# Skip term, scan 4 and a convolution moved in a batched Mamba and mixture-of-experts kernel

### What does this kernel compute?

```python
def _L0_attn_ref(hidden_states, ...):
    xz = hidden_states @ in_proj_w.T
    x, z = jnp.split(xz, 2, axis=-1)
    x_conv = lax.conv_general_dilated(x_t, conv_w, ..., padding=[(d_conv - 1, 0)], ...) + conv_b[None, :, None]
    x_bld = jax.nn.silu(x_conv).transpose(0, 2, 1)
    dt, Bm, Cm = jnp.split(x_bld @ x_proj_w.T, [dt_rank, dt_rank + n], axis=-1)
    delta = jax.nn.softplus(dt @ dt_w.T + dt_b)
    A = -jnp.exp(A_log)
    def step(h, inp):
        d_t, u_t, b_t, c_t = inp
        dA = jnp.exp(d_t[..., None] * A)
        h = h * dA + (d_t * u_t)[..., None] * b_t[:, None, :]
        y_t = jnp.einsum('bdn,bn->bd', h, c_t)
        return (h, y_t)
    ...
    y = ys.transpose(1, 0, 2) + x_bld * D        # skip term: x_bld * D
    y = y * jax.nn.silu(z)
    return y @ out_proj_w.T

def _L0_ffn_ref(hidden, ...):
    weights = ...                                # top 2 of 8 experts by softmax
    h1 = gelu(flat @ rw1 + rb1)                  # and a shared expert
    mixed = jnp.einsum('ted,te->td', expert_out, weights)
    return shared_out + mixed

h = _layernorm(x) * (1 + ca) + sa
x = x + ga * _L0_attn_ref(h, ...)
h = _layernorm(x) * (1 + cb) + sb
x = x + gb * _L0_ffn_ref(h, ...)
```

### What was edited?

Five moves; the arithmetic is the same.

- The skip term of every batch but the first is computed on ScalarE between weighted copies 2 and 3 of the experts, and no longer behind the last one.
- For batch 0 it stands in the head, behind the logarithm and a load of the exponential's table, and goes into gT_mix in place of skip.
- The semaphore of the decays is two, one for each parity of the batch.
- On VectorE scan 4 stands in front of split_h2 and logits.
- On TensorE state sum 12 leaves the end of its slot; it stands in the next slot behind the first half of the convolution. State sum 13 follows the second half, x_proj stands in front of state sum 15.

```diff
-        decay_done = sem("decay_done")
+        decay_done = [sem(f"decay_done{p}") for p in range(2)]
...
+        def skip_rows(b):
+
+            return gT_mix[:, :].rearrange("p (q t) -> p q t", q=Q) if b.i == 0 else skip
+
...
                         last = nc.tensor.matmul(Y[q][:, t * P:(t + 1) * P],
-                                                skip[:, q, t * P:(t + 1) * P], ident[:, :],
+                                                skip_rows(b)[:, q, t * P:(t + 1) * P],
+                                                ident[:, :],
                                                 start=(t == 0), stop=False, is_transpose=True,
                                                 skip_group_check=True)
...
                 if n:
                     conv_in(n, 0)
                 if a:
+                    y_add(a, UN - 4)
+                if n:
+                    conv_in(n, 1)
+                if a:
                     y_add(a, UN - 3)
-                if n:
-                    conv_in(n, 1)
-                if a:
                     y_add(a, UN - 2)
+                if n:
+                    x_proj(n)
+                if a:
                     y_add(a, UN - 1)
-                if n:
-                    x_proj(n)
                 if a:
                     g_transpose(a, n)
...
-                    if b:
+                    if b and u < UN - 3:
                         y_add(b, u - 1)
...
-                last.then_inc(decay_done, 1)
+                last.then_inc(decay_done[b.p], 1)
...
             def skip_term(n):
 
-                act.wait_ge(delta_done, Q * n.i + Q)
+                if n.i > 0:
+                    act.wait_ge(delta_done, Q * n.i + Q)
                 for q in range(Q):
                     act.wait_ge(xb_done, Q * n.i + q + 1)
-                    nc.scalar.activation(skip[:, q, :], du[:, n.p, q, :], ACT.Identity,
+                    nc.scalar.activation(skip_rows(n)[:, q, :], du[:, n.p, q, :], ACT.Identity,
...
                 if n:
                     softplus_log(n)
+                if n and n.i == 0:
+                    load_exp_table(n)
+                    skip_term(n)
                 if b:
                     decays(b, AHEAD + 2)
                 for j in range(DOWNS - 1):
                     if b:
                         decays(b, AHEAD + 3 + j)
+                    if n and n.i > 0 and j == 3:
+                        skip_term(n)
                     if n and j in (4, 5):
                         decays(n, j - 4)
...
                 if n:
-                    skip_term(n)
                     for u in range(3, AHEAD):
                         decays(n, u)
...
             def scan(b, u):
-                dve.wait_ge(decay_done, units_after(b, u))
+                dve.wait_ge(decay_done[b.p], (b.i // 2) * UN + u + 1)
...
                 if b:
                     scan_input(b, 4)
+                    scan(b, 4)
                 if a:
                     split_h2(a)
                     logits(a)
                 if b:
-                    scan(b, 4)
                     scan_input(b, 5)
                     scan(b, 5)
```

More of the change, by code:

```diff
@@ L659, in slots @@
                 if a:
-                    y_add(a, UN - 3)
+                    y_add(a, UN - 4)
                 if n:
@@ L663, in slots @@
                 if a:
+                    y_add(a, UN - 3)
                     y_add(a, UN - 2)
-                    y_add(a, UN - 1)
                 if n:
                     x_proj(n)
+                if a:
+                    y_add(a, UN - 1)
                 if a:
```

### What did one profiled run look like?

How to read it: one execution, slowest core, us unless ns; L and a number is a source line. 1 busy time by engine, 2 the same in 40 slices (tenths; PEclk the granted TensorE clock), 3 DMA queues, 4 the chain that set the end, 5 groups by cost and what they waited for, 6 DMA issues and landing times.

```text
span 759.5 us, 9754 instructions
## 1 busy us (share of the span) xinstructions
PE 625.6 (82%) x3662; PEld 490.2 (65%) x3662; DVE 589.6 (78%) x669; ACT 497.0 (65%) x893; POOL 322.5 (42%) x172
## 2 busy tenths in 40 slices
PE   6547369997899969996999969996999758996897
PEld 4214245877477945885577936795487747795776
DVE  4477999796989969896989788996988699794300
ACT  3557643899278954898288945897289904871363
POOL 1025455353644635443543545443534464563000
PEclk9868559999799989998899989997999957997599
DMA  6503334133431325123421423231422343210000
GB/s 199 224 1 128 110 139 169 57 110 113 138 129 57 112 81 186 55 112 112 154 113 55 157 90 134 80 123 76 148 105 95 128 138 112 81 46 15 0 1 15
DMA packets 26369, 77.80 MB, mean 102 GB/s; under 512 B 2817, under 2 KB 17234, under 8 KB 18130
## 3 DMA queue, kind: packets, MB, share of 16 engines
q1 hardware_dynamic: 25842, 76.75, 27.9%
q10 hardware_dynamic: 480, 0.43, 0.2%
HBM read 74.55 MB, written 2.62 MB: 102 GB/s over the span
## 4 chain that ended last, share of the span: by engine, by line
PE 58%; ACT 23%; DVE 9%; issue 5%; POOL 3%; DMA 1%; POOLq 0%; DVEq 0%; ACTq 0%
PE psum L477 11%; PE psum L633 11%; PE psum L504 8%; ACT decay L774 6%; ACT gT_mix L869 4%; PE psum L601 4%; DVE state L1076 3%; PE psum L602 3%; PE psum L603 3%; POOL state L403 3%; ACT h L903 3%; DVE psum L1067 3%; PE psum L643 2%; PE psum L549 2%; PE psum L528 2%
## 5 line engine op out<-in xcount | busy, mean ns | idle before, releaser
L403 POOL TENSOR_TENSOR state<-state,bc 128x1024 f32<-128x1024 f32 x128 | 302.4, 2363 | 355.8 <-DVE psum L1067 354.8
L1076 DVE TENSOR_TENSOR_SCAN state<-decay,psum 128x1024 f32<-128x1024 f32 x128 | 292.2, 2283 | 19.5 <-PE psum L477 4.2
L477 PE MATMUL psum<-ident,state 128*128 128x128 f32 x1024 | 149.3, 296 | 73.2 <-POOL state L403 73.2
L477 PEld LDWEIGHTS psum<-ident,state 128*128 128x128 f32 x1024 | 129.2, 153 | 94.9 <-POOL state L403 81.3
L774 ACT ACTIVATE decay<-delta,a_neg 128x511 f32<-128x511 f32 x256 | 167.1, 728 | 30.7 <-DVE state L1076 28.5
L1067 DVE TENSOR_TENSOR psum<-bc,du 128x1024 f32<-128x1024 f32 x128 | 157.6, 1231 | 5.0 <-DVE state L1076 0.5
L633 PE MATMUL psum<-down_w,h 128*128 128x128 f32 x1024 | 125.3, 276 | 0.0
L633 PEld LDWEIGHTS psum<-down_w,h 128*128 128x128 f32 x1024 | 119.2, 192 | 6.1 <-issue 6.1
L903 ACT ACTIVATE h<-psum,vec 128x512 f32<-128x512 f32 x144 | 97.0, 688 | 15.6 <-PE psum L603 14.2
L869 ACT ACTIVATE gT_mix<-psum,w 128x128 f32<-128x128 f32 x256 | 74.0, 387 | 25.0 <-PE psum L643 17.6
L504 PE MATMUL psum<-h_sb,conv_in_wT 128*128 128x512 f32 x128 | 66.5, 671 | 17.0 <-ACT z_silu L813 17.0
(11 more groups left out here) (137 smaller groups left out, 633.1 us busy)
## 6 DMA issues: line engine op xcount, KB each, us to landing
bc<-bc_rows SPq DMA_DIRECT2D x64, 1024.0 KB, 4.7
x_sb<-_attn_hidden_states_dram SPq DMA_DIRECT2D x9, 256.0 KB, 2.8
out_dram<-out_sb SPq DMA_DIRECT2D x8, 256.0 KB, 2.4
x<-_attn_hidden_states_dram SPq DMA_DIRECT2D x7, 256.0 KB, 3.1
h<-in_L_ffn_rw_dram SPq DMA_DIRECT2D x1, 1024.0 KB
bc_rows<-rows SPq DMA_DIRECT2D x8, 64.0 KB, 1.6
h<-in_L_wmod_dram ACTq DMA_DIRECT2D x1, 384.0 KB
h<-in_L_attn_in_proj_w_dram SPq DMA_DIRECT2D x1, 256.0 KB, 4.4
```

What stands on the lines that cost most here:

```text
L403: pool.tensor_tensor(state[:, u % STATE_RING, :, :], state[:, u % STATE_RING, :, :], bc[:, pair % BC_RING, 1, first:first + NU, :], ALU.mu ...
L477: last = nc.tensor.matmul(Y[q][:, t * P:(t + 1) * P], state[:, u % STATE_RING, s, t * P:(t + 1) * P], ident[:, :], start=False, stop=(u in ...
L1076: nc.vector.tensor_tensor_scan(state[:, u % STATE_RING, :, :].rearrange("p n t -> p (n t)"), decay[:, u % DECAY_RING, :, :].rearrange("p n ...
```

### How fast was the old version?

| | us |
|---|---|
| median of 3 runs | 754.61 |
| lowest, highest | 753.71, 760.47 |
| the profiled execution | 761.24 |
| its span in the profile | 759.5 |
| TensorE busy | 625.6 (82%) |
| VectorE busy | 589.6 (78%) |
| ScalarE busy | 497.0 (65%) |
| GpSimd busy | 322.5 (42%) |

### Did it help?

New time over old: 0.9534, so faster.

| | before | after |
|---|---|---|
| median us | 755.97 (4 runs) | 720.16 (4 runs) |
| lowest, highest | 753.71, 760.47 | 719.46, 725.36 |
| profiled execution, its span | 761.24, 759.5 | 720.62, 718.9 |

The ratio after/before is 0.9534, 95% interval [0.9469, 0.9599]. Forecast were 721 us, range 711 to 734.

What follows compares the result with a forecast made beforehand. VectorE was taken to set the pace, held up by ScalarE. Six batches at 5.1 us give 31 us, 32 with the start, perhaps 2 more from gate waits and clock: 754.6 - 33.6 = 721 us, range 711 to 734.

Steps and rivals of the forecast that it cites:

- du no longer waits: VectorE, product du: seven waits for the skip term, 39.6 us, 5.71 us in the batch shown; du finds it done.
- The copies end later: ScalarE, weighted copies: 1.32 us of skip term go where 0.73 us was idle; copies end about 0.6 us later.
- Scan 4 is worth nothing: VectorE ahead of the split: scan 4 fills the 1.82 us wait, lost again at the logarithm; nothing counted, 0.2 us lost.
- The split was forecast to start about 0.5 us later: VectorE, split of h behind scan 4: starts about 0.5 us later, and the logarithm follows it.
- the 2 us that a warmer clock might give: Whole kernel: shrinking gate waits and a warmer clock after the lost idle time may give 2 us more.
- 0.3 us for the gate: VectorE at the gate, per batch: a further 0.3 us may be lost.
- Six batches at 5.1 us, 31 us: Six steady batches: each gains 5.6 - 0.5 = 5.1 us, 31 us in all.
- 1 us at the start: Start of the kernel: z_silu comes only about 1.3 us earlier, taking the sum from 31 to 32 us.
- The head keeps little of its 5.8 us: First batch: du comes 5.8 us earlier, but scan 4 waits for TensorE's first state sum, only about 1.3 us earlier.
- TensorE's new order moves nothing by itself: TensorE: output transposes and convolution fill the 6.98 us gap; alone doesn't move VectorE, keeps projection, gate, residual off its path.
- The way to 765 us: Opposite outcome: copies, not du, set the batch; 1.3 and 0.5 us added in six batches; slower by over 1%: 0.02.

### Why was the prediction right, and where its steps missed?

The forecast was 721 us (711 to 734), measured were 720.16 us against 755.97, ratio 0.9534 [0.9469, 0.9599]. The main cause of the gain is the skip term of batches 1 to 7 on ScalarE: moved between the weighted copies. With this move alone the kernel took 724.02 us, ratio 0.9526 [0.9476, 0.9576]; with only this move undone it took 750.55 us, ratio 0.9882 [0.9824, 0.994], and VectorE waited 5.4 to 6.0 us for it in six batches again.

- **du no longer waits.** The step said that six steady waits of about 5.6 us ahead of du (the product delta * x on VectorE, which waits for the skip term) vanish, because delta was ready long before and ScalarE had room in front of a weighted copy. This held: 5.4 to 5.7 us of idle time ahead of du became none, in every batch.
- **The copies end later.** Expected were 0.6 us for ScalarE's weighted copies of expert outputs, since 1.32 us of work went into 0.73 us of idle time. From the logarithm's start (410.20 before, 388.24 after) to the output rows (436.97, 415.39) it is 26.77 us before and 27.15 after, 0.4 us more. That cost nothing that the trace shows: in this batch VectorE waited for ScalarE nowhere behind the logarithm.
- **Scan 4 is worth nothing.** The forecast was that this scan, put ahead of the split (of h for the experts' up projection), fills the 1.82 us there and gives them back at the logarithm. That held: with scan 4 alone put back the ratio was 0.951 [0.9451, 0.9569]. The wait for the logarithm was 1.7 to 2.0 us in the two batches whose clock held and 3.2 us in the three whose clock fell at the up projection, so the forecast size holds only with the clock. A sixth wait, 4.4 us, stands in the last batch that has one, where there were 1.9 us before; with the clock held it was still 4.0 us.
- **The missed term: the clock ahead of the up projection.** Nothing in the sum was for it. The split was forecast to start about 0.5 us later; it began 1.3 us behind the end of its input (none before), TensorE stood 0.89 us between the router and the first up matmul, and in four of seven batches its granted clock then went from 1.00 to 0.50, from 2.4 to 1.2 GHz. Nine up matmuls then followed each other at 0.43 us in place of 0.23 us. With eight transposes whose result isn't used put in that gap the clock held, a batch took 76.8 us in place of 78.3, and the kernel 714.04 us, ratio 0.94 [0.9352, 0.9448]. So the change as made left 6 to 8 us lying, by the medians of 720.16 and 721.90 us. The Trainium skill, "TensorE: Matmul & The Clock Gate", section "What's actually happening", says that the gate has these two states and is set by how busy TensorE has been recently; the levels and the effect of the transposes agree. The stand alone isn't the whole condition: in another batch the same 0.89 us were followed by full clock. The clock also fell at a second place, the z projection of the next batch, eight matmuls some microseconds ahead: once in the six batches of after (2.71 us in place of 1.89), three times with the skip term moved alone. What decides was not tried.
- **A second missed size, the other way: the clock behind state sum 12.** Before, TensorE stood 6.98 us ahead of state sum 12 (its eight transposes that add a scan's product into Y), in each of six batches, and went on at 0.50. Over the six microseconds behind the stand the clock was 0.51 to 0.54 in three batches, and there the gate waited 1.1 to 1.2 us; it was 0.70 in two, and there the gate didn't wait (the sixth waited 0.8 us, as it does after). With the skip term early the stand is gone and the clock is 1.00 there, also in TensorE's old order. The prediction had it among the 2 us that a warmer clock might give, and charged 0.3 us for the gate on the other side. The gate waits 0.6 us in four of the six batches now, and in five of the six not at all with TensorE's order put back. The two clock effects roughly cancel in the profiled executions: three gate waits gone, 3.5 us, against three logarithm waits 1.5 us longer, 4.6 us. That the total came out within 1 us of the forecast owes something to luck.
- **Six batches at 5.1 us, 31 us.** Measured in the profiled executions: 36.1 us, 6.0 each, so the batch was sized 0.9 us too small. In a batch of 83.0 us that became one of 78.3: du -5.7, split wait -1.8, the split itself -0.5 (1.17 to 0.67 us), logarithm +3.2, gate +0.6, together -4.2 of -4.7; the last 0.5 us are in no single wait. A batch of 83.0 us became 76.8 where the clock held: its logarithm wait is 1.66 us. Another 4.5 us, for which the sum had 1 us at the start, lie in equal parts ahead of the first residual addition and behind the last.
- **The head keeps little of its 5.8 us.** The step said that scan 4 of the first batch hangs on TensorE's first state sum and on z_silu, which comes 1.3 us earlier. z_silu came 1.5 us earlier (47.34 to 45.85) and du 6.1 us (42.50 to 36.42), the wait of that scan grew from 4.17 to 9.44 us, and 0.8 us stayed. The mechanism held, the size nearly.
- **TensorE's new order moves nothing by itself.** With it alone put back the ratio was 0.9553 [0.9473, 0.9633], with the change whole, on the same chip, 0.9494 [0.9392, 0.9596]: the difference isn't resolved, and steady batches whose clock held took 76.7 us with the old order and 76.8 us with the new. The gap in front of state sum 12 closes through the early skip term: in the old order 1.1 us or less are left of it. The new order with the late skip term leaves 2.1 us in five of six batches.

The way to 765 us, the copies setting the batch, didn't come about: du doesn't wait for anything any more.

### What carries over to other kernels?

A small operation at the end of one engine's order can hold up another engine for far longer than it takes (here 1.3 us of work, 5.7 us of wait): look for the engine that sets the pace, the wait in its steady batches, and then for the earliest place in the waited-for engine's order at which all inputs are there, best in front of something that idles anyway. A wait filled on the pacing engine is worth nothing if what it delays comes back as a longer wait a few steps on; follow the delayed instruction to the next meeting of the two engines before you count it. After a reordering, look at the granted clock in windows around each new stand of TensorE, even one under a microsecond, and try filler work for TensorE there: here eight unused transposes won 6 to 8 us, while the moves beside the main one added nothing that was measured.

### What was not expected of the hardware?

The same split on VectorE (two inputs from SBUF, 512 columns) took 0.67 us when GpSimd's multiplication had ended or was ending (365.56 to 367.92, split at 367.82), 1.17 us when it began 0.6 us ahead of that end (388.61 to 390.97, split at 390.35), and 1.90 us when it began 1.35 us ahead of it (367.28 to 369.64, split at 368.29). In the last two cases it ended 0.55 us behind GpSimd, as if it had run only then. So did all 15 splits, in three kernels, that began 0.6 us or more ahead of that end. The Trainium skill, "GPSIMD Engine Reference", section "1. Specifications", lists the SBUF interfaces as shared with VectorE, with contention for instructions that have two SBUF inputs; the times of these splits agree:

```profile
367.82 0.67 DVE L1192 TENSOR_TENSOR h_lo<-h,h_hi 128x512 fp32r<-128x512 f32 x1
365.56 2.36 POOL L407 TENSOR_TENSOR state<-state,bc 128x1024 f32<-128x1024 f32 x1 [2.63 <-DVE psum L1079]
```

```profile
388.61 2.36 POOL L403 TENSOR_TENSOR state<-state,bc 128x1024 f32<-128x1024 f32 x1 [2.84 <-DVE psum L1067]
```

The 1.90 us are those of the kernel after with scan 4 back behind the split. So an earlier start bought the split nothing, and TensorE stood 0.88 us behind it all the same.
